# The last batch's attention outputs stay on chip: denominators spread by a matmul, inverted and projected by group of heads

### What is the reference?

```python
scores = jnp.einsum('blhd,bshd->bhls', q, k) / math.sqrt(D_HEAD)
weights = jax.nn.softmax(scores, axis=-1)
out = jnp.einsum('bhls,bshd->blhd', weights, v).reshape(B, L, D_MODEL)
return out @ W_o.T
```

### What does the change do?

For the last batch nothing is stored to DRAM. For each group j a matmul with `den_marks` copies the denominator row of each head to its 32 partitions in PSUM, VectorE inverts that and multiplies `o_sb[:, j]` by it in place, and the projection sums four matmuls over the groups, with the output weights laid out on the same partitions (`w_o_by_group`, zero elsewhere). Groups 0 to 2 take a slot of the ring inside the loop; group 3 is done after it. The order and the banks of the projections after the loop change too. The weights by group are filled by eight more loads at the start, after a memset, and `den_marks` by a ninth.

```diff
--- before.py
+++ after.py
@@ -90,6 +90,8 @@
         self.gate_b = sb("gate_b", [P, EXPERTS + 2])
         self.marks = sb("marks", [P, 2, P])
         self.part_marks = sb("part_marks", [P, 2])
+        self.den_marks = sb("den_marks", [P, P])
+        self.w_o_by_group = sb("w_o_by_group", [P, 2, HEADS // 4, D])
         self.before_ones = sb("before_ones", [P, P], BF16)
         self.all_ones = sb("all_ones", [P, P], BF16)
         self.rank = sb("rank", [P, EXPERTS])
@@ -105,6 +107,7 @@
         self.ln_loaded = self.sem("ln_loaded")
         self.x_loaded = [self.sem(f"x_loaded{c}") for c in range(CHUNKS)]
         self.rows_zeroed = self.sem("rows_zeroed")
+        self.groups_zeroed = self.sem("groups_zeroed")
 
 
         self.q_dram = dram("q_dram", [BATCH, PARTS, P, SEQ], BF16)
@@ -160,7 +163,7 @@
             dve.wait_ge(zeroed, 2)
 
 
-WEIGHT_LOADS = 16
+WEIGHT_LOADS = 25
 
 
 def by_member(ap):
@@ -191,8 +194,11 @@
         (k.gate_w[:, 0:EXPERTS], a["gate_w"]), (k.gate_w[:, EXPERTS:], a["coef_w"]),
         (k.res[:], a["mlp"][EXPERTS]), (k.gate_b[:], a["gate_b"]), (k.rank[:], a["rank"]),
         (k.up_to[:], a["up_to"]), (k.row_marks[:], a["row_marks"]), (k.slot_marks[:], a["slot_marks"]),
-        (k.part_marks[:], a["part_marks"]),
+        (k.part_marks[:], a["part_marks"]), (k.den_marks[:], a["den_marks"]),
+        *((k.w_o_by_group[32 * g:32 * g + DH, i], w.rearrange("(j g d) o -> g d j o", j=HEADS // 4, d=DH)[g])
+          for i, w in enumerate((a["w_o"], a["a_w"][5])) for g in range(4)),
     ]
+    sp.wait_ge(k.groups_zeroed, 1)
     for dst, src in loads:
         sp.dma_start(dst, src).then_inc(loaded, 16)
 
@@ -267,6 +273,8 @@
         @block.gpsimd
         def _(pool):
             if first:
+                pool.memset(k.w_o_by_group[:], 0.0).then_inc(k.groups_zeroed, 1)
+                pool.wait_ge(k.groups_zeroed, 1)
                 for i in range(2):
                     set_ones(k, i, extra, pool)
                 pool.wait_ge(extra, 4)
@@ -674,7 +682,7 @@
     sp.dma_start(k.v_sb[par][:].rearrange("p t h w -> p (t h w)"), k.v_dram[b]).then_inc(sem, 16)
 
 
-def attend(k, loads, stores, w_out, bias, dst, name):
+def attend(k, loads, stores, w_out, w_groups, bias, dst, name):
 
     nc = k.nc
     UNITS = 2 * HEADS
@@ -691,12 +699,15 @@
     O_STEP = BLOCKS // GROUPS
     PROBS = 8
 
+    DEN_STEPS = [(BATCH - 1) * UNITS + LAG + 8 * j + 14 for j in range(GROUPS - 1)]
     ring_order = []
     for step in range(BATCH * UNITS + LAG):
         if step >= LAG:
             ring_order.append(("keys", step - LAG))
         if step < BATCH * UNITS:
             ring_order.append(("queries", step))
+        if step in DEN_STEPS:
+            ring_order.append(("den", DEN_STEPS.index(step)))
     ring_place = {tile: n for n, tile in enumerate(ring_order)}
 
     with ExitStack() as ctx:
@@ -716,6 +727,7 @@
         o_sb = sb("o_sb", [P, GROUPS, SEQ])
         o_num = sb("o_num", [P, SEQ])
         o_den = sb("o_den", [P, SEQ])
+        inverse = sb("inverse", [P, 2, SEQ])
         den = sb("den", [P, SEQ // DH])
         maxes = k.maxes
         m_thrice = sb("m_thrice", [P, MR])
@@ -732,13 +744,17 @@
         k_scored, exp_done, pv_done, o_moved = map(sem, ("k_scored", "exp_done", "pv_done", "o_moved"))
         o_stored, n_loaded, d_loaded, d_inverted, d_stored, d_spread, o_free = map(sem, (
             "o_stored", "n_loaded", "d_loaded", "d_inverted", "d_stored", "d_spread", "o_free"))
-        biased, out_multiplied, out_added, last_divided = map(sem, (
-            "biased", "out_multiplied", "out_added", "last_divided"))
+        biased, out_multiplied, out_added = map(sem, ("biased", "out_multiplied", "out_added"))
+        g_spread, g_inverted, g_divided = map(sem, ("g_spread", "g_inverted", "g_divided"))
         block = ctx.enter_context(nc.Block())
 
         def ring_slot(kind, n):
 
             return ring[:, ring_place[kind, n] % 3]
+
+        def out_bank(b):
+
+            return (ring[:, 2, 0], ring[:, 2, 1], ps_o[:, 1])[b % 3]
 
         def units_of(r):
 
@@ -819,15 +835,6 @@
                 if 1 <= r < BATCH:
                     store_outputs(sp, r)
 
-            store_outputs(sp, BATCH)
-            sp.wait_ge(o_stored, 16 * 4 * BATCH)
-            sp.wait_ge(o_free, BATCH)
-            for j in range(GROUPS):
-                heads = slice(32 * j, 32 * j + 32)
-                sp.dma_start(o_den[heads, :], o_rows[j, :, DH:, :].to_broadcast([4, DH, SEQ])
-                             ).then_inc(d_spread, 16)
-                sp.dma_start(o_num[heads, :], o_rows[j, :, 0:DH, :]).then_inc(n_loaded, 16)
-
         @block.tensor
         def _(pe):
             def await_ring(kind, n):
@@ -835,7 +842,7 @@
                 place = ring_place[kind, n]
                 if place >= 3:
                     before, m = ring_order[place - 3]
-                    pe.wait_ge(exp_done if before == "keys" else q_maxed, m + 1)
+                    pe.wait_ge({"keys": exp_done, "queries": q_maxed, "den": g_inverted}[before], m + 1)
 
             def rows_of(m, n):
                 return slice(m * ROW_TILE, m * ROW_TILE + n)
@@ -903,6 +910,11 @@
                 if i == 1:
                     last.then_inc(pv_done, 1)
 
+            def spread_den(j, out):
+
+                pe.wait_ge(o_moved, GROUPS * (BATCH - 1) + j + 1)
+                pe.matmul(out, k.den_marks[:], o_sb[:, j, :], start=True, stop=True).then_inc(g_spread, 1)
+
             for r in range(BATCH + 1):
                 for w, two in units_of(r):
                     if two and two[0] < BATCH:
@@ -913,6 +925,10 @@
                         n = two[0] * BLOCKS + two[1] - PV_LAG
                         if 0 <= n < BATCH * BLOCKS:
                             apply_v(*divmod(n, BLOCKS))
+                    if r * UNITS + w in DEN_STEPS:
+                        j = DEN_STEPS.index(r * UNITS + w)
+                        await_ring("den", j)
+                        spread_den(j, ring_slot("den", j)[:, 0])
                     if r >= 1 and w == 1:
                         turn_maxes(r - 1, 1)
                     if r < BATCH and w == UNITS // 2 + 1:
@@ -920,24 +936,46 @@
 
             pe.wait_ge(q_maxed, UNITS * BATCH)
             pe.wait_ge(exp_done, UNITS * BATCH)
-            for b in range(BATCH):
-                if b < BATCH - 1:
-                    pe.wait_ge(o_free, b + 2)
-                else:
-                    pe.wait_ge(last_divided, 1)
-                if b >= 6:
-                    pe.wait_ge(out_added, b - 5)
+            pe.wait_ge(g_inverted, GROUPS - 1)
+            def project_outputs(b):
+
+                pe.wait_ge(o_free, b + 2)
+                if b == 2:
+                    pe.wait_ge(o_moved, GROUPS * BATCH)
+                if b >= 3:
+                    pe.wait_ge(out_added, b - 2)
                 for t in range(TPB):
                     at = b * SEQ + t * P
-                    last = pe.matmul(ring[:, b % 6 // 2, b % 2, t * P:(t + 1) * P], k.x_feat[:, at:at + P],
+                    last = pe.matmul(out_bank(b)[:, t * P:(t + 1) * P], k.x_feat[:, at:at + P],
                                      w_out, start=True, stop=True)
                 last.then_inc(out_multiplied, 1)
+
+            for b in range(BATCH - 3):
+                if b == 2:
+                    spread_den(GROUPS - 1, ps_o[:, 0])
+                project_outputs(b)
+            for j in range(GROUPS):
+                pe.wait_ge(g_divided, j + 1)
+                for t in range(TPB):
+                    last = pe.matmul(ring[:, t // 2, t % 2, 0:P], o_sb[:, j, t * P:(t + 1) * P],
+                                     w_groups[:, j, :], start=(j == 0), stop=(j == GROUPS - 1))
+            last.then_inc(out_multiplied, 1)
+            for b in range(BATCH - 3, BATCH - 1):
+                project_outputs(b)
 
         @block.vector
         def _(dve):
             for i in range(2):
                 dve.memset(ps_o[:, i], 0.0).then_inc(o_zeroed, 1)
             by_pair = maxes[:].rearrange("p (f m c) -> p f m c", f=2, m=2)
+            def divide_group(j, spread_out):
+
+                dve.wait_ge(g_spread, j + 1)
+                dve.reciprocal(inverse[:, j % 2], spread_out).then_inc(g_inverted, 1)
+                dve.wait_ge(g_inverted, j + 1)
+                dve.tensor_tensor(o_sb[:, j, :], o_sb[:, j, :], inverse[:, j % 2],
+                                  ALU.mult).then_inc(g_divided, 1)
+
             for r in range(BATCH + 1):
                 for w in range(UNITS):
                     if r < BATCH:
@@ -948,20 +986,24 @@
                     if r >= 2 and w == 12:
                         dve.wait_ge(d_loaded, 16 * GROUPS * (r - 1))
                         dve.reciprocal(den[:], den[:]).then_inc(d_inverted, 1)
+                    if r * UNITS + w in DEN_STEPS:
+                        j = DEN_STEPS.index(r * UNITS + w)
+                        divide_group(j, ring_slot("den", j)[:, 0])
 
```

(26 more changed lines are left out.)

### What does the profiler show before the change?

The page is one execution under the profiler, slowest core; times in us unless marked ns, Lnnn a source line. Parts: engine busy times, 40 slices in busy tenths (PEclk is TensorE's granted clock), DMA queues, the critical chain, the costliest instruction groups (busy, mean ns, idle before and its releaser), DMA issues. The chain is left out here.

```text
span 1779.0 us, 31616 instructions
## 1 busy us (share of the span) xinstructions
PE 1425.6 (80%) x11904; PEld 624.3 (35%) x11904; DVE 1311.9 (74%) x1900; ACT 1116.1 (63%) x1538; POOL 442.1 (25%) x521
## 2 busy tenths in 40 slices
PE   2469999997688947479999996447999999778894
PEld 1212222222557944112222222311222222255794
DVE  6899999992562237899999992789999999255222
ACT  6428888886423424348888885634888888542341
POOL 3420111110264544400111110251011111026454
PEclk9859999999599977769999999586999999958997
DMA  7521222211013741511222211051122221101375
GB/s 219 197 76 53 75 75 73 73 47 40 1 66 107 222 124 46 182 65 58 75 71 66 75 48 34 12 207 64 59 75 69 65 73 49 37 1 67 119 214 166
DMA packets 101819, 153.17 MB, mean 86 GB/s; under 512 B 22924, under 2 KB 70940, under 8 KB 100819
## 3 DMA queue, kind: packets, MB, share of 16 engines
q1 hardware_dynamic: 96690, 142.89, 26.0%
q0 software_dynamic: 4992, 8.45, 1.4%
HBM read 99.78 MB, written 52.15 MB: 85 GB/s over the span
## 5 line engine op out<-in xcount | busy, mean ns | idle before, releaser
L946 DVE TENSOR_REDUCE maxes<-f_att_ring 128x2 f32<-128x1024 f32 x512 | 602.9, 1219 | 26.8 <-PE f_att_ring L853 17.3
L992 ACT ACTIVATE f_att_probs<-f_att_ring 128x1024 f32<-128x1024 f32 x512 | 518.7, 1036 | 79.1 <-PE f_att_ring L877 70.8
L898 PE MATMUL f_att_ps_o<-f_att_probs,v 128*9 128x256 f32 x4096 | 319.8, 385 | 4.2 <-ACT f_att_probs L992 4.0
L946 DVE TENSOR_REDUCE maxes<-a_att_ring 128x2 f32<-128x1024 f32 x256 | 301.3, 1219 | 14.6 <-PE a_att_ring L853 10.0
L992 ACT ACTIVATE a_att_probs<-a_att_ring 128x1024 f32<-128x1024 f32 x256 | 259.2, 1036 | 38.9 <-PE a_att_ring L877 34.7
L853 PE MATMUL f_att_ring<-k_stack,q_stack 48*128 48x512 bf16 x1024 | 210.6, 410 | 66.9 <-PEq L1496 28.6
L877 PE MATMUL f_att_ring<-q_stack,k_stack 51*128 51x512 bf16 x1024 | 202.7, 392 | 7.3 <-DMA q_stack<-f_att_m_part 6.7
L898 PE MATMUL a_att_ps_o<-a_att_probs,v 128*9 128x256 f32 x2048 | 159.2, 384 | 2.1 <-ACT a_att_probs L992 2.0
L1306 ACT ACTIVATE f_moe_hidden<-f_moe_psh,f_moe_weights 128x256 f32<-128x256 f32 x184 | 76.7, 470 | 120.7 <-PE f_moe_psh L1253 117.0
L853 PE MATMUL a_att_ring<-k_stack,q_stack 48*128 48x512 bf16 x512 | 105.1, 409 | 40.3 <-PEq L450 19.4
L877 PEld LDWEIGHTS f_att_ring<-q_stack,k_stack 51*128 51x128 bf16 x1024 | 49.2, 93 | 222.5 <-DVE maxes L946 133.8
(11 more groups left out here) (182 smaller groups left out, 1744.8 us busy)
## 6 DMA issues: line engine op xcount, KB each, us to landing
f_moe_weights<-in_mlp SPq DMA_DIRECT2D x46, 578.0 KB
q_stack<-q_dram SPq DMA_DIRECT2D x96, 96.0 KB
k_stack<-k_dram SPq DMA_DIRECT2D x96, 96.0 KB
v<-v_dram SPq DMA_DIRECT2D x24, 288.0 KB, 4.2
q_dram<-f_proj_part SPq DMA_DIRECT2D x16, 384.0 KB, 2.8
k_dram<-f_proj_part SPq DMA_DIRECT2D x16, 384.0 KB, 2.6
q_stack<-q_dram SPq DMA_DIRECT2D x96, 64.0 KB
k_stack<-k_dram SPq DMA_DIRECT2D x96, 64.0 KB
```

What stands on the lines that cost most here:

```text
L898: last = pe.matmul(ps_o[32 * g:32 * g + VW, j % 2, q], v_sb[b % 2][:, kt, 4 * j + g, :], probs[:, (8 * j + 2 * kt + g // 2) % PROBS, g % 2 ...
L946: dve.tensor_reduce(by_pair[:, half, :, c], ring_slot("queries", r * UNITS + w), AX.X, ALU.max).then_inc(q_maxed, 1)
L992: act.activation(probs[:, v % PROBS], ring_slot("keys", b * UNITS + v), ACT.Exp, scale=SCALE).then_inc(exp_done, 1)
```

### How fast was the old version?

| | |
|---|---|
| time, median of 3 runs | 1778.75 us (1777.67 to 1782.38) |
| profiled execution, its own time | 1780.94 us |
| its span | 1779.0 us |
| TensorE busy | 1425.6 us (80%) |
| VectorE busy | 1311.9 us (74%) |
| ScalarE busy | 1116.1 us (63%) |
| GpSimd busy | 442.1 us (25%) |
| mean granted TensorE clock | 0.891 of full speed |

### What happened to the run time?

The edit saved 0.62% of the run time.

| | before | after |
|---|---|---|
| time, median | 1778.72 us (4 runs, 1777.67 to 1782.38) | 1769.05 us (4 runs, 1766.68 to 1769.97) |
| ratio | | 0.9938, 95% interval 0.9922 to 0.9954 |
| profiled execution, its own time | 1780.94 us | 1769.97 us |
| its span | 1779.0 us | 1768.1 us |

A forecast was written before the change was run, and what follows sets the result against it. It took each attention's end to be bound by a DRAM round trip, not an engine: 9.1 us gained less 3.7 lost, net 5.4, times three 16; at most 1 us at the start. Forecast 1763 us, between 1752 and 1771.

The forecast's parts named there:

- the shorter tail: End of each attention: without DMA the tail, 21.1 us in the middle attention, ends near 11.5; 9.1 us gained an attention.
- the slots held against ScalarE: Loop's end: spreads hold ring slots until their reciprocals have read them; ScalarE idles 1.6 to 2 us for groups 0 and 1.
- forecast 11.5: Tail, from the first projection matmul: two batches, spread, reciprocal, multiply and six adds on VectorE end near 11.5 us.
- The wait for the last-but-one reciprocal: Tail of each attention: this reciprocal may hold the start up by 0.5 us.
- a hold of some 5.4 us: Loop's end, from the slot's release: spread 0.9, latency 0.2, reciprocal 3.35, two key matmuls and a handover 0.8 us.
- the 3.7 us as the whole price: Loop's end: ScalarE's idle time for groups 0 and 1 loses 3.7 us an attention, since ScalarE sets the pace there.
- The start: Kernel start: nine more loads move the weights' copy from 19.72 by 5 to 7 us; at most 1 us shows.

### Why was the prediction right, and where it was off?

The time was forecast at 1763 us, within 1752 to 1771, and is 1769.05. The direction and both mechanisms held, the shorter tail and the slots held against ScalarE; the gain is 9.7 us instead of 16, mainly because the cost at the loop's end was put too low. That the time lies inside the range is in part luck: the stretches that the forecast has terms for gave back 5.0 us, which by themselves make 1773.7, above the range. The rest came from steps that the change does not touch (below).

**Main cause of the gain: the last batch's round trip through DRAM is off the path.** Before, the last batch's outputs and denominators went to DRAM and back before they could be projected; the change divides them on chip. Forecast were 9.1 us an attention. The tail, from the last matmul with the values to the last add, fell from 21.35, 21.02 and 20.84 us to 12.81, that is by 24.8 us in the three attentions. From the first projection matmul on it takes 11.65 us (forecast 11.5). The wait for the last-but-one reciprocal in front of it was put at 0.5 us and is 1.16, which is most of what is missing to 9.1.

**The spreads in the loop take slots that ScalarE's next scores need: right in kind, wrong in size.** The ring's three PSUM slots take turns for all scores, and each of three groups of denominators now holds one until VectorE has inverted it. Forecast were 1.6 to 2 us of idle ScalarE for each of two groups, 3.7 us an attention, from a hold of some 5.4 us, though its four terms (0.9, 0.2, 3.35, 0.8) sum to 5.25. In the trace it is 5.0, from the start of the spread matmul to the exponential that its slot delays (1069.45 to 1074.46 in the middle attention). The first attention shows ScalarE idle for 1.58 us twice and, in the score behind a spread, 0.19 us twice, and its loop's end, from the last row maximum to the last exponential, is 4.1 us longer. With all spreads put after the loop the loop's end took 23.54 us, as before the change; with the slot given back after a copy of 0.69 us, and the reciprocal done from the copy, it took 24.12 us. So it is the holding of the slot through the 3.36 us reciprocal that costs, and not the spread matmuls.

**The step that failed is the 3.7 us as the whole price: it left out TensorE's clock.** It priced ScalarE's idle time alone. In the second and third attention the loop's end is 7.0 us longer, not 4.1. TensorE idles 1.71 us in front of each key score that waits for its slot; behind that wait pairs of key scores take up to 0.61 us instead of 0.39, at a granted clock of 0.50, and over the whole loop's end it is 0.89. With matmuls of 512 and 256 columns put into that idle time, the slot held as long as ever, the pairs took 0.39 us again, the granted clock was 1.00, and the loop's end 27.67 us in all three attentions: 2.9 us less in the two that had lost the clock. Whether a given wait of 1.71 us costs the clock differs from one attention to the next with the same instructions. The loop's ends cost 18.2 us together where 11.1 were forecast.

**The start: at most 1 us forecast, by way of nine loads; it is 0.7 to 1.6, by another way.** The forecast had the loads move GpSimd's copy of the weights from 19.72 by 5 to 7 us. It moved by 0.95, to 20.67: before and after, it starts as the last of GpSimd's `k_stack` memsets ends (19.66 and 20.60), so it had not been waiting for loads. What moved it is the new memset of 0.95 us, which runs ahead of the old ones. It moves VectorE too: a small operation of VectorE ends only when a GpSimd memset ends: at 9.01 us before, at 9.85 in a kernel that has only the start of the change, 9.95 in the changed one. The Trainium skill, SBUF — State Buffer, section "SBUF: two separate sides", has a VectorE operation in a two-port mode and a GpSimd operation share one pair of ports under an exclusive lock that is held for a whole instruction. The equal end times agree with that; the mode of the operation is seen in no run here. The first transposes start 0.95 us later in the changed kernel, and its first query score 1.6 (91.02 against 89.47); for the other 0.6 us in between no cause is shown. In two traces of the kernel with the start alone the first score comes 0.7 and 0.8 us later. That kernel, timed, gave a ratio of 1.0000 (0.9988 to 1.0012).

**What the stretches leave open.** Tail, loop's end and start sum to -24.8 + 18.2 + 1.6 = -5.0 us; measured were -9.7, by the interval -8.2 at the least, and -11.0 between the two profiled executions. The rest lies in the steps of the loops ahead of the last row maximum, 955.5 us before and 948.5 after in the two traces, where no instruction changed. They differ between executions: 953.5, 948.8 and 958.1 us in three traces of kernels that have the old end (two of the one with the new start alone, one of the one with the new tiles alone), 951.0, 950.3 and 953.1 in three more that keep the last batch on chip. Part of it is ScalarE waiting at the turn of a batch for the store of the batch before. The waits, before and after:

```profile
ACT f_att_o_sb L973 <- DMA o_dram<-f_att_o_sb: 4.1, 5, 1.9
ACT a_att_o_sb L973 <- DMA o_dram<-a_att_o_sb: 3.6, 3, 2.0
```

```profile
ACT f_att_o_sb L1015 <- DMA o_dram<-f_att_o_sb: 1.8, 5, 0.4
ACT a_att_o_sb L1015 <- DMA o_dram<-a_att_o_sb: 1.0, 3, 0.5
```

These are total, times and longest in us: 7.7 us before, 2.8 after. A long one can cost more than its length, as TensorE's clock can fall behind it. In the third attention before the change, by the timeline and by two stretches (from:to, length, busy us of PE, PEld, DVE, ACT and POOL with their counts, granted clock, DMA share, GB/s):

```profile
1358.47 0.58 ACT L973 COPY f_att_o_sb<-f_att_ps_o 128x512 f32<-128x512 f32 x1 [1.94 <-DMA o_dram<-f_att_o_sb]
...
1360.04 0.39 PE L853 MATMUL f_att_ring<-k_stack,q_stack 48*128 48x512 bf16 x2 [2.11 <-ACT f_att_probs L992]
...
1362.60 0.61 PE L877 MATMUL f_att_ring<-q_stack,k_stack 51*128 51x512 bf16 x2
```

```profile
1345.00:1360.00 15.00, 12.61 (x131) 3.32 (x123) 12.91 (x11) 12.02 (x16) 2.99 (x5) 1.00 0.26 74
1361.30:1364.60 3.30, 3.30 (x25) 0.45 (x24) 2.55 (x3) 2.05 (x2) 0.00 (x0) 0.50 0.16 49
```

The same clock of 0.50 follows a wait of TensorE of 1.59 us at 1401.89; the trace after the change has no fall of the clock there. By the loops' ends two such falls cost some 2.9 us, an estimate, so these and the 4.9 us less of waiting cover the 7.0 us between the two traces. That the new end makes the waits shorter is suggested, not shown: the kernels with the old end had 4.1, 5.6 and 8.9 us of them in their other traces, those with the new end 1.5, 3.7 and 4.1, so the two overlap, and no way is known by which it could. Neither the start's additions nor the tiles' places do it: each alone measured no difference.

### What carries over to other kernels?

When a new user is put into a ring that feeds the pacing engine, count how long it holds its slot against the work that the other slots hold: here 4.6 us, begun 0.5 us into four exponentials of 3.9, and 0.4 us more until the next scores are there, which leaves ScalarE the 1.6 us idle. If the consumer is slow, copy out of the slot first and work on the copy; that one copy of 0.69 us a group took the ratio to the kernel before from 0.9938 to 0.9835. And price a wait of TensorE by what its matmuls cost behind it, not by its length alone.

### What was not expected of the hardware?

- A reciprocal of 128x512 takes 3.36 us on VectorE, from PSUM (3357 to 3359 ns in twelve) as from SBUF (3.35), where a copy or multiply of the same size takes 0.69. The Trainium skill, VectorE: DVE Perf Modes, section "Walkthrough: the 8-slice pipeline in each mode", says that a reciprocal runs as an iterative divide with a repeat count of 8. The ratio of the times here is 4.9; the steps inside are seen in no run here.
- Behind idle times of 1.71 us TensorE's granted clock fell from 1.00 to 0.50 in four of six places: pairs at up to 0.61 us against 0.39. In the first attention it fell behind neither of its two. Nothing of the change is needed for it: in the steps of the loops ahead of the last row maximum the clock fell eight times in the eight traces, each time behind or in a wait of TensorE of 1.6 to 2.3 us that began with ScalarE waiting for a store.
- A memset of GpSimd and a VectorE operation on 128x8 elements ended together in four traces (at 9.01, 9.95, 9.85 and 8.76 us); the operation was stretched to as much as 2.10 us, where the same one takes 0.17 at 29.88.
